# Row transposes of an attention and mixture-of-experts kernel moved from TensorE to VectorE by way of DRAM

### Which function is being tuned?

```python
x = L0_attn_hidden_states                        # (4, 1024, 512) float32
x = x + _L0_attn_ref(_layernorm(x), ...)         # 16 heads of 32
x = x + _L0_ffn_ref(_layernorm(x), ...)          # 8 experts, top 2, hidden 2048

def _L0_attn_ref(hidden_states, q_w, q_b, k_w, k_b, v_w, v_b, o_w, o_b):
    q = _heads(hidden_states @ q_w.T + q_b, b, s)
    k = _heads(hidden_states @ k_w.T + k_b, b, s)
    v = _heads(hidden_states @ v_w.T + v_b, b, s)
    qp = jax.nn.elu(q) + 1.0
    kp = jax.nn.elu(k) + 1.0
    kv = jnp.einsum('bhsd,bhse->bhde', kp, v)
    z = jnp.einsum('bhsd,bhd->bhs', qp, kp.sum(axis=2))[..., None]
    attn = jnp.einsum('bhsd,bhde->bhse', qp, kv) / (z + EPS)
    out = attn.transpose(0, 2, 1, 3).reshape(b, s, HID)
    return out @ o_w.T + o_b

def _L0_ffn_ref(x, gating_w, w1, b1, w2, b2):
    gates = jax.nn.softmax(x_flat @ gating_w, axis=-1)
    topk_w, topk_idx = jax.lax.top_k(gates, TOP_K)
    ...                                          # each expert takes up to 1280 rows
    h = jnp.maximum(jnp.einsum('ecd,edh->ech', buf, w1) + b1[:, None, :], 0.0)
    out_e = jnp.einsum('ech,ehd->ecd', h, w2) + b2[:, None, :]
    ...                                          # weighted sum of each token's two
```

### What was edited?

Tiles of x from 11 to 31, and tiles of attention from 0 to 19, are no longer turned by TensorE. SyncE stores the tile in DRAM by column quarters and loads it back, so that each quarter of the partitions holds one quarter of the columns; VectorE then transposes it in 32 by 32 blocks into `x32` or `a32`, from which the high and low parts are made. The other tiles stay on TensorE, with the same order of columns (every fourth) as VectorE's, and the weights are loaded in that order. In VectorE's step the norm of x (from tile 11) now stands behind the keys' addition, and the low parts behind the keys' maximum; in ScalarE's step the high parts stand behind the keys' exponential. Besides, the 27 one-column matmuls ahead of the first products go, and four early row gathers are spread over three steps.

```diff
...
@@ -61,6 +61,8 @@
 
     normed_quads = normed.rearrange("t (b r) -> (t b) r", b=QUADS)
     QUAD = P // QUADS
+    x_quads = nc.dram_tensor("x_quads", [NTILES, QUADS * P * P], F32).ap()
+    a_quads = nc.dram_tensor("a_quads", [NTILES, QUADS * P * P], F32).ap()
     table = nc.dram_tensor("slot_table", [SLOTS + PAD_SLOTS, 2], F32).ap()
 
     ctx = ExitStack()
@@ -114,6 +116,7 @@
         xt_lo = sa("xt_lo", [P, KC, S], F32R)
         whi["q"], wlo["q"] = sa("wq_hi", [P, KC, D], F32R), sa("wq_lo", [P, KC, D], F32R)
         xn = sa("xn", [P, 2, D])
+        x32 = sa("x32", [P, D])
         kt = sa("kt", [P, D])
         ke = sa("ke", [P, D])
         kp = sa("kp", [P, 2, D])
@@ -243,6 +251,9 @@
         N_ATT = B * QC
 
         MATRICES = "vkqo"
+        BY_FOURS = "vkqo"
+        X_QUADS = 11
+        A_QUADS = 20
         MATRIX_STEPS = (2, 2, 5, 8)
 
         STATS, NORM, TURN_X, VK, KV, QUERY = 0, 1, 2, 3, 4, 6
@@ -260,6 +271,7 @@
         LANDED = 6
         EARLY_BATCHES = 2
         EARLY_TABLE = (EARLY_BATCHES - 1) * NT + ROUTE + LANDED
+        EARLY_GATHERS = {EARLY_TABLE + 1: (0, 1), EARLY_TABLE + 2: (2,), EARLY_TABLE + 3: (3,)}
         EARLY_TURN = {EARLY_TABLE + 4: (0, 1), EARLY_TABLE + 6: (2, 3)}
         EARLY_LOADS = {NTILES + VK: 0, NTILES + VK + 3: 1, NTILES + VK + 6: 2, NTILES + VK + 9: 3}
         EARLY_W1 = {EARLY_TABLE + 2: 0, EARLY_TABLE + 9: 1}
@@ -408,9 +420,37 @@
                     sp.wait_ge(x1_done, v - RRING + 1)
                 sp.dma_start(xr[:, v % RRING, :], xrows[v // NT, v % NT]).then_inc(r_landed[v % RRING], 16)
 
+            def x_done(v):
+
+                return 16 * (v - X_QUADS + 1)
+
+            def send_x(v):
+
+                sp.wait_ge(xn_done, v + 1)
+                sp.dma_start(x_quads[v].rearrange("(b p r) -> p b r", b=QUADS, p=P),
+                             xn[:, v % 2, :].rearrange("p (b r) -> p b r", b=QUADS)).then_inc(x_sent, 16)
+
+            def return_x(v):
+
+                sp.wait_ge(x_sent, x_done(v))
+                sp.dma_start(xn[:, v % 2, :], x_quads[v].rearrange("(p d) -> p d", p=P)).then_inc(x_back, 16)
+
+            def send_a(v):
+
+                sp.wait_ge(at_done, v + 1)
+                sp.dma_start(a_quads[v].rearrange("(b p r) -> p b r", b=QUADS, p=P),
+                             at[:, v % 2, :].rearrange("p (b r) -> p b r", b=QUADS)).then_inc(a_sent, 16)
+
+            def return_a(v):
+
+                sp.wait_ge(a_sent, 16 * (v + 1))
+                sp.dma_start(at[:, v % 2, :], a_quads[v].rearrange("(p d) -> p d", p=P)).then_inc(a_back, 16)
+
             def load_half(m, w, half):
 
-                sp.dma_start(matrix_half(m, half), w[256 * half:256 * (half + 1), :].rearrange("(c p) d -> p c d", p=P)) \
+                by_fours = w.rearrange("(p c) d -> p c d", c=KC)[:, 2 * half:2 * half + 2, :]
+                in_turn = w[256 * half:256 * (half + 1), :].rearrange("(c p) d -> p c d", p=P)
+                sp.dma_start(matrix_half(m, half), by_fours if MATRICES[m] in BY_FOURS else in_turn) \
                     .then_inc(st_landed[2 * (m % 2) + half], 16)
 
             def load_matrix(m, w):
@@ -473,6 +513,8 @@
                 sp.dma_start(b2_cur[:], b2v.rearrange("a d -> (a d)").partition_broadcast(P)).then_inc(b2_landed, 16)
 
             for t in range(1, STEPS):
+                if t - 1 in range(X_QUADS, NTILES):
+                    send_x(t - 1)
                 if tile_at(t, -3) is not None:
                     load_x(t + 3)
                 if t == 4:
@@ -488,6 +530,12 @@
                 for lag, tiles in ((OUT + 1, range(0, FRESH)), (OUT + 2, range(FRESH, NTILES))):
                     if t - lag in tiles:
                         store_normed(t - lag)
+                if t - 1 in range(X_QUADS, NTILES):
+                    return_x(t - 1)
+                if t - NUM in range(0, A_QUADS):
+                    send_a(t - NUM)
+                if t - NUM in range(0, A_QUADS):
+                    return_a(t - NUM)
                 if t == NTILES + VK:
                     sp.wait_ge(k_full, NTILES)
                 if t in EARLY_LOADS:
@@ -711,7 +759,8 @@
                         pool.wait_ge(x1n_stored[i], 16 * (EARLY_BATCHES * NT // 2))
                     pool.wait_ge(xg_cleared, 1)
                     pool.wait_ge(tabg_landed, 32)
-                    for h in range(BT):
+                if t in EARLY_GATHERS:
+                    for h in EARLY_GATHERS[t]:
                         nc.gpsimd.indirect_dma_start(
                             out=xg[:, h, :], out_offset=None, in_=normed[0:EARLY_BATCHES * S, :],
                             in_offset=bass.IndirectOffsetOnAxis(ap=tab_g[:, h, 0:1].bitcast(I32), axis=0),
@@ -850,6 +899,18 @@
                 if split:
                     w2_split(e + 1, 7)
 
+            def x_hi(src, v):
+
+                if v >= 8:
+                    act.wait_ge(q_full, KC * (v // 4 - 1))
+                split_hi(src, xt_hi[:, :, P * (v % NT):P * (v % NT + 1)], xt_hi_done)
+
+            def a_hi(src, v):
+
+                if v >= 2:
+                    act.wait_ge(o_full, v - 1)
+                split_hi(src, at_hi[:, v % 2], att_hi_done)
+
             def gate_turned(c):
 
                 act.wait_ge(wot_full, c + 1)
@@ -888,10 +949,9 @@
                     matrix_hi(0, 0)
                 v = tile_at(t, TURN_X)
                 if v is not None:
-                    act.wait_ge(xt_full, v + 1)
-                    if v >= 8:
-                        act.wait_ge(q_full, KC * (v // 4 - 1))
-                    split_hi(bank[0], xt_hi[:, :, P * (v % NT):P * (v % NT + 1)], xt_hi_done)
+                    if v < X_QUADS:
+                        act.wait_ge(xt_full, v + 1)
+                        x_hi(bank[0], v)
                 if t == MATRIX_STEPS[0]:
                     matrix_hi(0, 1)
                     act.wait_ge(gw_landed, 16)
@@ -910,11 +970,9 @@
                     nc.scalar.activation(whi["o"][:, :, D:DE],
                                          bank[6][:, 0:KC * E].rearrange("p (c e) -> p c e", e=E), ACT.Copy).then_inc(wog_hi, 1)
                 v = tile_at(t, TURN_A)
-                if v is not None:
-                    act.wait_ge(att_full, v + 1)
-                    if v >= 2:
-                        act.wait_ge(o_full, v - 1)
-                    split_hi(bank[7], at_hi[:, v % 2], att_hi_done)
+                if v is not None and v >= A_QUADS:
+                    act.wait_ge(att_full, v - A_QUADS + 1)
+                    a_hi(bank[7], v)
                 for lag, tiles in ((OUT + 1, range(0, FRESH)), (OUT + 2, range(FRESH, NTILES))):
                     if t - lag in tiles:
                         normalize_x1(t - lag)
@@ -932,6 +990,14 @@
                     nc.scalar.activation(ke[:], kt[:], ACT.Relu, scale=-1.0).then_inc(km_done, 1)
                     act.wait_ge(km_done, v + 1)
                     nc.scalar.activation(ke[:], ke[:], ACT.Exp, scale=-1.0).then_inc(ke_done, 1)
+                v = tile_at(t, TURN_X)
+                if v is not None and v >= X_QUADS:
+                    act.wait_ge(x_turned, v - X_QUADS + 1)
+                    x_hi(x32, v)
+                v = tile_at(t, TURN_A)
+                if v is not None and v < A_QUADS:
+                    act.wait_ge(a_turned, v + 1)
+                    a_hi(a32, v)
                 r = tile_at(t, QUERY)
                 if r is not None:
                     act.wait_ge(q_full, r + 1)
@@ -1122,10 +1188,15 @@
                 if split:
                     w2_lo_part(e + 1, 7)
 
+            def quads_turned(dst, src):
+
+                return ve_.transpose(dst.rearrange("p (k i a) -> p k a i", k=KC, a=QUADS),
+                                     src.rearrange("p (a j k) -> p k a j", a=QUADS, k=KC))
+
             def normalize_x(v):
 
                 dve.wait_ge(rstd_done, v + 1)
-                if v >= 2:
+                if 2 <= v < X_QUADS + 2:
                     dve.wait_ge(xt_full, v - 1)
                 ve_.tensor_scalar(xn[:, v % 2, :], xb[:, v % XRING, :], mv[:, v, 0:1], rstd[:, v:v + 1],
                                   ALU.subtract, ALU.mult).then_inc(xn_done, 1)
@@ -1233,6 +1304,16 @@
                         src.rearrange("p (g c) -> p g c", c=W)[:, :, 0:P].rearrange("p g (h c) -> p g h c", h=HPG),
                         zi[:, 1, gs, :].unsqueeze(3).to_broadcast([P, ng, HPG, HEAD_DIM]), ALU.mult)
                 ins.then_inc(at_done, 1)
+
+            def a_lo(src, v):
+
+                dve.wait_ge(att_hi_done, v + 1)
+                split_lo(src, at_lo[:, v % 2], at_hi[:, v % 2], att_lo_done)
+
+            def a_rows_turned(v):
+
+                dve.wait_ge(a_back, 16 * (v + 1))
+                quads_turned(a32[:], at[:, v % 2, :]).then_inc(a_turned, 1)
 
             PARTS = (6, 6, 8, 6, 6)
 
@@ -1341,12 +1422,21 @@
                 ve_.tensor_copy(rec[:, b % 2, :, :, 0].bitcast(I32), ids).then_inc(rec_done, 1)
```

(76 more changed lines are left out.)

### What did one profiled run look like?

One profiled execution on the slowest core, in us unless ns is written; L12 is line 12 of the kernel. 1 busy time (PEld: TensorE's weight loads), 2 busy tenths in 40 slices (PEclk: granted clock), 3 DMA queues, 4 the chain that ended last, 5 costly groups with the idle time before them and its releaser, 6 DMA issues.

```text
span 1996.8 us, 29787 instructions
## 1 busy us (share of the span) xinstructions
PE 1959.7 (98%) x10302; PEld 1731.3 (87%) x10303; DVE 979.5 (49%) x1800; ACT 629.9 (32%) x977; POOL 791.8 (40%) x972
## 2 busy tenths in 40 slices
PE   8999999999999999999999999999999999999996
PEld 8899999988889989898998788889988988988995
DVE  5355666666634554356434533454346345445442
ACT  4433434345322332234222322332224223223321
POOL 2112225165654553364346152343361450550641
PEclk9999999999999999999999999999999999999998
DMA  7212223136321531054104312342044143243321
GB/s 172 91 39 79 73 77 80 60 100 199 98 49 23 163 90 24 18 147 106 25 23 116 110 33 51 107 97 27 19 116 115 27 116 101 41 96 103 58 42 21
DMA packets 124176, 156.32 MB, mean 78 GB/s; under 512 B 37328, under 2 KB 70224, under 8 KB 124112
## 3 DMA queue, kind: packets, MB, share of 16 engines
q1 hardware_dynamic: 93744, 112.13, 18.4%
q0 software_dynamic: 30368, 43.35, 12.8%
HBM read 113.32 MB, written 42.10 MB: 78 GB/s over the span
## 4 chain that ended last, share of the span: by engine, by line
PE 96%; DVE 1%; issue 1%; ACT 0%; DMA 0%; POOL 0%; SPq 0%; DVEq 0%; POOLq 0%; ACTq 0%
PE bank L1535 18%; PE bank L1539 18%; PE bank L1538 18%; PE pair_v L1535 8%; PE pair_v L1538 8%; PE pair_v L1539 8%; PE pair_o L1539 5%; PE pair_o L1535 5%; PE pair_o L1538 5%; PE bank L1545 1%; PE bank L1660 1%; PE pair_o L1756 1%; PE pair_v L1756 1%; DMA stage<-L_attn_v_w_dram 0%; PE pair_o L1660 0%
## 5 line engine op out<-in xcount | busy, mean ns | idle before, releaser
L1084 DVE CAST h_hi<-h 128x512 fp32r<-128x512 f32 x320 | 140.8, 440 | 763.7 <-ACT h L813 763.6
L642 POOL DMA_INDIRECT out_dram<-ys,tab_s x80 | 136.1, 1701 | 654.0 <-DVE ys L1077 634.6
L609 POOL DMA_INDIRECT xg<-normed,quad_rows x304 | 305.8, 1006 | 103.3 <-issue 86.8
L1538 PE MATMUL bank<-w_lo,h_hi 128*128 128x512 f32 x752 | 295.1, 392 | 0.0
L1539 PE MATMUL bank<-w_hi,h_lo 128*128 128x512 f32 x752 | 294.8, 392 | 0.0
L1535 PE MATMUL bank<-w_hi,h_hi 128*128 128x512 f32 x752 | 293.0, 390 | 0.0
L813 ACT ACTIVATE h<-bank,b_cur 128x512 f32<-128x512 f32 x160 | 110.4, 690 | 508.3 <-PE bank L1539 508.0
L813 ACT ACTIVATE h<-pair_v,b_cur 128x512 f32<-128x512 f32 x160 | 110.4, 690 | 492.8 <-PE pair_v L1539 492.7
L1535 PE MATMUL bank<-et_hi,w_hi 128*128 128x384 f32 (+1 forms) x640 | 229.4, 358 | 7.9 <-issue 6.7
L1086 DVE TENSOR_TENSOR h_lo<-h,h_hi 128x512 fp32r<-128x512 f32 x320 | 223.4, 698 | 11.0
L1539 PE MATMUL bank<-et_hi,w_lo 128*128 128x384 f32 (+1 forms) x640 | 228.1, 356 | 0.0
(11 more groups left out here) (271 smaller groups left out, 3707.3 us busy)
## 6 DMA issues: line engine op xcount, KB each, us to landing
w_raw<-L_ffn_w_dram SPq DMA_DIRECT2D x128, 512.0 KB, 4.0
xb<-_attn_hidden_states_dram SPq DMA_DIRECT2D x32, 256.0 KB, 2.7
xr<-_attn_hidden_states_dram SPq DMA_DIRECT2D x32, 256.0 KB, 3.3
out_dram<-x SPq DMA_DIRECT2D x32, 256.0 KB, 3.4
normed<-x1n SPq DMA_DIRECT2D x32, 256.0 KB, 3.7
xg<-normed,quad_rows POOLq DMA_INDIRECT x304, 2.5
normed<-zrow SPq DMA_DIRECT2D x1, 2048.0 KB, 8.2
out_dram<-zrow SPq DMA_DIRECT2D x1, 2048.0 KB, 14.2
```

The source lines that it names most:

```text
L609: nc.gpsimd.indirect_dma_start(out=xg[:, h, P * a:P * (a + 1)], out_offset=None, in_=normed_quads, in_offset=bass.IndirectOffsetOnAxis(ap= ...
L642: nc.gpsimd.indirect_dma_start(out=out, out_offset=bass.IndirectOffsetOnAxis(ap=tab_s[:, h, 0:1].bitcast(I32), axis=0), in_=ys[:, h, :], i ...
L1084: ve_.tensor_copy(h_hi[:, mm % 4, :], h32[:, mm % 2, :]).then_inc(h_split_hi, 1)
L1538: mm_(out_, lh, rl, start=False, stop=False, skip_group_check=shared)
```

### What were the times without the change?

| what | value |
|---|---|
| median of 3 runs | 1998.45 us |
| the profiled execution, its own time | 1998.44 us |
| its span | 1996.8 us |
| TensorE busy over the span | 1959.7 us (98%) |
| VectorE busy over the span | 979.5 us (49%) |
| TensorE busy, 200 to 400 us | 99.76 and 100.00 of each 100 us |
| VectorE busy, 200 to 400 us | 65.26 and 62.57 of each 100 us |
| VectorE: norm of x (L1130), mean, 250 to 450 us | 543 ns |
| VectorE: statistics of the residual (L1186, L1188), mean | 685 and 182 ns |
| VectorE: keys' addition (L1195), keys' maximum (L1202), mean | 692 and 725 ns |
| VectorE: `xt_lo` and `at_lo` (L1038), mean | 689 and 690 ns |
| transfer of 256 KB, issue to landing, median, 250 to 400 us | 3.0 to 3.8 us |

### What did the forecast say?

TensorE was taken to bound the attention stage; waiting on VectorE's chain was to add 14 to 18 us over 20 steps, plus 2 to 4 us where routing crowds VectorE, giving 2017 us, range 2001 to 2032 us.

### What happened to the run time?

Run time went up by 1.4%.

The changed kernel takes 2029.67 us, the median of 10 runs (2018.92 to 2032.99), against 1998.42 us (1995.64 to 2012.03) for the kernel before. The ratio is 1.0139, with a 95% interval of 1.0113 to 1.0164: slower by over 1%. The profiled execution spans 2031.9 us, 35.1 us more than before.

The account below looks back on a forecast made before the run.

Parts of the forecast that it names:

- The main cause: Attention stage: TensorE's next V product needs xt_lo, now split on VectorE behind the keys' addition, which waits for K's end.
- The chain's length: VectorE, keys' addition through two stream transposes to the splits: 6.4 us summed, about 5.9 us with overlaps.
- The step's length: Attention step: 9.0 less 0.4, plus 0.2, 5.9 of chain and 0.2, is 14.9 us, against 14.0 to 14.2 before.
- The gain of the removed turnings: TensorE: 41 turnings of about 0.4 us removed, worth 16 to 18 us if nothing came in their place.
- the other way out that the prediction named: Attention stage: VectorE and ScalarE reach x's split before TensorE's queries end, the removed turnings are kept in full, 1982 us.
- The crowded steps: Attention steps where routing work crowds VectorE: 2 to 4 us more, on top of 14 to 18 us over 20 steps.
- That the transfers would fit: Attention stage: the two transfers of each tile have most of a step and should just fit.
- the sentence that counted loads, gathers and dropped matmuls as nothing: Whole kernel: loads, gathers and the dropped one-column matmuls were counted as nothing.

### Why was the prediction right, and where it was too small?

The prediction was 2017 us, slower, with a range of 2001 to 2032 us; measured were 2029.67 us, against 1998.42 us before.

**The main cause was named: TensorE's next V product now waits for a chain on VectorE that begins only when the K product has ended.** In 21 steps TensorE waits 27.9 us in all for `xt_lo`, the low part of x's turned rows, against 0.9 us before. The proof is the changed kernel with nothing moved but x's turning and split, from behind the keys' addition to the start of the step: these waits go to 0.3 us, the plain step falls from 14.68 to 13.07 us, the 20 steps that turn both kinds of rows by 26.0 us, and the kernel takes 1996.62 us, 33 us less than the changed one (some 10 of the 33 are the pause described below). The stream transposes, the transfers and VectorE's amount of work are the same there. Turning all attention rows on TensorE again, which takes one transpose of 1.1 us out of the chain, also ends the wait in plain steps (13.66 us, and 2008.47 us for the kernel). With all of x back on TensorE and attention's rows still on VectorE the wait is gone as well and the plain step is 13.55 us; that kernel took 2015.78 us, with a long pause of 15.1 us in the profiled execution and one step in which attention's rows came back from DRAM 4.2 us late.

**The chain's length was right.** Forecast were about 5.9 us, and the durations and overlaps named there give 5.8. Measured were 5.78 us for the nine instructions from the keys' addition to the end of x's split. The two transposes take 1.19 and 1.12 us, a little longer than the one that they were priced by.

**The step's length was nearly right.** Forecast were 14.9 us, measured 14.65 to 14.69. Half of the 0.2 us is the chain's rounding, the other half the end: the V product follows the end of the split by 0.06 us and not by 0.2.

**The gain of the removed turnings was real.** 20 steps each lose two turnings of about 0.4 us on TensorE. With x's turning and split at the start of the step the plain step is 0.9 us shorter than before (13.98 to 13.07). Of the 16 to 18 us forecast for the case that nothing stands in the way only 7.2 are seen over the 20 steps, 280.5 to 273.3 us: 5.9 us are lost in step 28 (14.16 to 20.07), and in three other steps with routing work next to nothing is gained. So the other way out that the prediction named, 1982 us, was not reached by that kernel: its 1996.62 us cannot be told from the 1998.81 us of the kernel before beside it (ratio 0.9954 to 1.0004).

**The crowded steps were priced together about right.** The 20 steps grew by 18.7 us; forecast were 14 to 18 and 2 to 4 on top for routing work. Of the growth, 3.8 us are step 28 alone, in which GpSimd scatters the routing table: the norm of x, now in the middle of VectorE's step, waits 1.4 us for the factor that GpSimd makes, and TensorE waits 2.8 us.

**That the transfers would fit was right with little to spare.** VectorE never waits for returned rows in the changed kernel. With the norm of x back at the end of the step, x's rows are sent later and attention's, behind them in SyncE's order, later still: VectorE waits 19.5 us for attention's rows in 13 steps, and the kernel takes 2044.28 us, 26.5 us more than the changed kernel run beside it. That is what the norm in the middle and the order of the sends are for.

**The step that failed is the sentence that counted loads, gathers and dropped matmuls as nothing, and with it everything behind the stage.** Two terms were left out. From the last keys' addition to the expert stage 4.6 us were lost, 3.0 of them in one wait of the early turning for its gathers: the last of them is now issued two steps later, at 482.15 us, and lands at 485.67, where TensorE's wait ends, while before it had landed 7 us ahead of its use. And the pause at TensorE's first change of expert was 15.4 us in the profiled execution, against 5.0 before. This second term was not a fixed price of the change: run once more, the unaltered changed kernel had a pause of 5.8 us in its profile and a median of 2017.78 us, with nearly the same steps (300.9 us for the 20, against 299.2).

About 10 us of the 31 between the two first medians are therefore put down to how often the long pause fell into the runs. This is shown for the two profiled executions, 9.6 us of pause in 9.8 us of span; for the other runs it is argued from their times. Compared in the lowest runs of each, the change costs about 20 us (2015.8 to 2021.2 against 1995.5 to 1999.1), and by the profile with the short pause 25 us (2022.1 against 1996.8 us of span). Why an execution has two transfers of instructions or five around this pause is open, and so is whether they cause it; the 27 dropped one-column matmuls are not needed for the short one, as the changed kernel has had it with them (4.9 us, and a median of 2018.70 us) and without them.

**Some of the closeness is luck.** The forecast was 19 us more than before, the lowest runs say about 20. In it the plain steps were some 4 us too long (0.2 us in each), which makes up for most of the 4.6 us that were counted as nothing. And the first median, 2029.67 us, came to lie only 2 us inside the range because of a pause that nobody had priced.

The Trainium skill, "VectorE: DVE Perf Modes", section "The three transpose paths", says that VectorE transposes 32 by 32 blocks and not a full 128 by 128 tile. This kernel is built for that: the way through DRAM brings the quarters to their partitions, by two transfers for each tile, of 2.5 to 4 us each in the median. That page's table gives TensorE 390 ns and VectorE 311 ns for one 128 by 128 transpose of 16-bit values. No run here shows 16-bit values; with 32-bit values a tile of four such blocks cost TensorE about 0.4 us and VectorE 1.1 to 1.2 us, so that VectorE is the slower of the two here.

### What carries over to other kernels?

When work moves off the engine that bounds the kernel, ask first what that engine waits for next, and where in the other engine's order the result now stands: here 0.4 us per turning were removed and a chain of 5.8 us was put into a gap of about 4.7 us (from the start of what follows the K product to the end of the queries, 341.60 to 346.33 us). Freed work pays only if the result is ready by the time at which it used to be needed; moving x's transpose and the two halves of its split to a place where VectorE was mostly idle shortened the steps by more (26.0 us) than the change had lengthened them (18.7 us). And look at every stage of the profile, not only the changed one, and at how the single times are spread, before a difference of half a per cent is put down to a change.

### What I had not expected of the hardware

A single wait of TensorE of 2.8 us in step 28 was followed by a lower clock: at 332.4 us the matmuls of the V product start 0.22 us apart, where it is 0.12 in the plain step, and the granted clock is at its lower level of 1.2 GHz for 3.4 us (a mean of 0.83 over 10 us below: 0.17 x 10 / 0.5). In the second profile of the same kernel the same wait was followed by 6.8 us at 1.2 GHz (a mean of 0.66 over the same 10 us), and step 28 took 19.8 us in place of 18.0. The waits of 1.3 us in the other steps left the clock at 2.4 GHz. The length of the wait alone does not decide it: with the one-column matmuls put back TensorE waited 2.9 us for its gathers until 482.7 us, and the clock stayed at 2.4 GHz from 480 to 490 us. The windows 331 to 341 and 347 to 357 us of the changed kernel (busy time of each engine, granted clock, DMA share, GB/s):

```profile
331.00:341.00 10.00, 9.72 (x58) 9.02 (x59) 5.81 (x20) 1.79 (x4) 6.53 (x9) 0.83 0.64 157
...
347.00:357.00 10.00, 9.36 (x67) 8.86 (x68) 4.79 (x13) 2.48 (x6) 6.93 (x10) 1.00 0.65 173
```

The pause at the first change of expert is the other: in one and the same program it was 5.8 us with two transfers of instructions around it and 15.4 us with five. In the other profiles it was 4.9 to 5.5 us with two, and 13.9 or 15.1 us with five.
